# Causal attention without mask products on TensorE, its diagonal masked on VectorE and GpSimd, with two PSUM banks for the maxima and three for the exponentials

## The chip, the cores and the metric

The kernel runs on one core of one Trainium2 chip. The metric is the device time of one execution in microseconds (us), the median of several runs. A core has five engines that run side by side and meet only through semaphores: TensorE (PE, matrix products into PSUM), VectorE (DVE), ScalarE (ACT), GpSimd (POOL) and SyncE (SP, which here only issues DMAs). Each engine takes its instructions strictly in the order of the program.

## The reference

The model has four layers, each an attention or mixing part and a feed-forward part. The change touches one function, which serves layers 0 and 1. In layer 0 it computes, for 1024 tokens, 256 features and 16 heads of 16:

```python
scores = jnp.einsum('bhqd,bhkd->bhqk', qn, kn) / jnp.sqrt(jnp.asarray(hd, x.dtype))
causal = jnp.tril(jnp.ones((C, C), bool))
scores = jnp.where(causal, scores, jnp.finfo(scores.dtype).min)
w = jax.nn.softmax(scores, axis=-1)
a = jnp.einsum('bhqk,bhkd->bhqd', w, v)
```

Layer 1 has the same causal softmax over its own queries, keys and values, from four plain projections. A query may see the keys up to its own position; the rest of the scores count as minus infinity.

## The kernel before

`attention_stage` runs once for layer 0 (its tiles are named at0...) and once for layer 1 (at1...). The 16 heads are worked in four groups of four. Queries and keys lie in stacks of 96 rows (six slots of 16 features, the bf16 parts of an fp32 number), so that one bf16 product of 96 rows gives a score at near fp32 precision. Two passes are made over the scores of a group.

**The maxima.** For each head, the 8 query tiles of 128 queries are multiplied with the keys in chunks of up to 512 keys. `MAX_CHUNKS` lists 12 chunks a head: tile qt has a chunk of the keys 0 to 511 (or up to its own end), and from qt = 4 on a second one. The widths are, in order, 128, 256, 384, 512, then for qt = 4 to 7 always 512 followed by 128, 256, 384, 512. The chunk that holds a tile's own keys is on the diagonal: 8 of the 12. PE writes the product (line 581) into one of `SB` banks of PSUM and, on the diagonal, adds a second product of a constant 128x128 matrix (`m.above`, -1e30 above the diagonal) with the identity (line 584). DVE takes the row maximum of a bank in one TENSOR_REDUCE (line 711). After 12 chunks five small DVE operations (lines 716 to 720) split the negated maximum into three bf16 parts; PE turns them (line 592, eight small products, `max_rows`) and ACT copies them into three further rows of the query stack (line 661, `place_max`).

**The exponentials.** With the 99 rows the product of keys and queries (line 608) yields scores less their row's maximum, transposed: 128 keys by up to 512 queries. `STEPS` lists 12 steps, (query half, key tile): four of half 0 with widths 512, 384, 256, 128, then eight of half 1 with widths 512 five times, 384, 256, 128. Each step has one unit per head, so a group has 48 units, 32 of them on the diagonal (the first four and the last four steps); these get a mask product too (line 611). PE writes a unit into one of `TB` banks, ACT takes the exponential into one of eight slots of `probs` (line 675), and PE multiplies it with the values of the four heads (line 627, `values`), 8 instructions a step in fp32. GpSimd copies the values of a group, tile by tile, into `vg` (line 701). ACT copies each half of the result out (line 665).

**What sets the order.** The maxima of group 0 run alone, at the start. Then `group(g)` weaves, on PE, the 48 units of group g with the 48 chunks of group g+1: after unit u come the chunks `CHUNKS_AFTER[u]` and, six units after a head's last chunk, its `max_rows`; the values of step s come after the last unit of step s+1. The last group has no chunks beside it and may use all five banks. PE waits at each chunk until the chunk `SB` places ahead of it has been reduced, and at each unit until the unit `TB` places ahead has been exponentiated:

```python
if not (first and n < SB):
    pe.wait_ge(s_red, g * NMAX + n - SB + 1)
...
behind = TB if u < TB else banks
pe.wait_ge(exp_done, g * NEXP + u - behind + 1)
```

Groups 1 and 2 are one body in a hardware loop (`Fori`) on PE and ACT, and on DVE groups 1 to 3 are. At the end of the stage an output stage follows behind a barrier of all engines.

## Time and profile before

| | us |
|---|---|
| median of 3 runs | 1100.17 (1099.32 to 1102.05) |
| the profiled execution | 1099.4 |
| its span | 1097.5 |
| attention of layer 0, maxima of group 0 alone | 90.5 to 123.0 |
| attention of layer 0, groups 0, 1, 2 (first exponential of each) | 124.17, 161.90, 200.57 |
| attention of layer 0, last group | 238.79 to 260.5 |

The attention of layer 1 repeats this from 404.6 to 574.5. The two take 340 of the 1097.5 us.

How to read it: "busy" is the sum of an engine's work; instructions of one engine may overlap by the latency of their pipeline, so start to start is shorter than the duration shown. A row of the timeline gives the start, the time from the first start to the last end of a run of like instructions, and in brackets the idle time ahead and what ended it. "<-issue" is idle time that nothing in the profile explains. PEclk is the granted clock of TensorE as a share of 2.4 GHz.

### The profile page before, as it was taken

How to read it: one execution, taken by the hardware profiler on the slowest of the kernel's cores; microseconds unless marked ns; L12 is line 12 of the kernel's file. 1: busy time of each engine (PE TensorE's matmuls, PEld its weight loads, DVE VectorE, ACT ScalarE, POOL GpSimd, SP SyncE). 2: the span in 40 equal slices, each digit the busy share in tenths (PEclk: the TensorE clock that was granted, in tenths of full speed). 3: DMA queues.
4: the chain of work that ended last, by engine and by line, in shares of the span. 5: the costliest groups of instructions: out<-in, count | busy, mean ns of one | idle time of the engine just before them, and what ended most of it. 6: DMA issues, size and time to landing. Idle time of an engine off the chain costs nothing. (4 is left out here: it accounts for less than half of the span.)

```text
span 1097.5 us, 15089 instructions
## 1 busy us (share of the span) xinstructions
PE 852.9 (78%) x4786; PEld 544.2 (50%) x4786; DVE 653.3 (60%) x1493; ACT 443.0 (40%) x869; POOL 127.0 (12%) x153
## 2 busy tenths in 40 slices
PE   2447899899499787999996897237569999938797
PEld 2332333344388653344335687224336666627586
DVE  5888777643764577867706687305327762155475
ACT  4131476676431332767684542214112222123453
POOL 0632000000100040000000000100410000140053
PEclk9865699999799785999998898658879999969798
DMA  7016200000000355000000000793111111130001
GB/s 249 12 59 205 87 1 1 1 1 1 1 1 1 126 189 159 1 1 1 0 1 1 1 1 1 245 388 131 53 43 48 47 40 48 36 99 0 1 1 39
DMA packets 46261, 63.72 MB, mean 58 GB/s; under 512 B 8566, under 2 KB 31734, under 8 KB 46198
## 3 DMA queue, kind: packets, MB, share of 16 engines
q1 hardware_dynamic: 44662, 58.71, 16.2%
q0 software_dynamic: 1536, 4.20, 1.1%
q8 instruction: 36, 0.59, 0.2%
q14 instruction: 27, 0.22, 0.1%
HBM read 47.23 MB, written 15.47 MB: 57 GB/s over the span
## 5 line engine op out<-in xcount | busy, mean ns | idle before, releaser
L711 DVE TENSOR_REDUCE at1mx<-at1scores 128x1 f32<-128x512 f32 (+1 forms) x192 | 97.2, 552 | 33.2 <-PE at1scores L584 18.3
L711 DVE TENSOR_REDUCE at0mx<-at0scores 128x1 f32<-128x512 f32 (+1 forms) x192 | 96.9, 552 | 33.2 <-PE at0scores L584 18.2
L675 ACT ACTIVATE at0probs<-at0scores 128x512 f32<-128x512 f32 (+3 forms) x192 | 84.8, 507 | 33.9 <-PE at0scores L611 17.7
L675 ACT ACTIVATE at1probs<-at1scores 128x512 f32<-128x512 f32 (+3 forms) x192 | 84.8, 507 | 33.9 <-PE at1scores L611 17.7
L965 PE MATMUL f2ps<-gu_raw,f2xT_b 128*128 x184 | 84.9, 605 | 1.0 <-ACT f2xT_b L1041 0.6
L1046 ACT ACTIVATE f2sg<-f2ps 128x512 f32<-128x512 f32 x31 | 18.5, 597 | 134.4 <-PE f2ps L965 102.9
L581 PE MATMUL at1scores<-ks,qs 96*128 (+2 forms) x192 | 64.8, 377 | 8.3 <-DMA ks<-scratch 4.6
L581 PE MATMUL at0scores<-ks,qs 96*128 (+2 forms) x192 | 64.8, 377 | 7.4 <-DMA ks<-scratch 3.6
L1135 DVE TENSOR_TENSOR f2h<-f2sg,f2ps 128x512 f32<-128x512 f32 x31 | 21.3, 686 | 79.7 <-ACT f2sg L1046 59.7
L608 PE MATMUL at0scores<-qs,ks 99*128 (+4 forms) x192 | 59.2, 336 | 9.9 <-ACT at0probs L675 6.3
L608 PE MATMUL at1scores<-qs,ks 99*128 (+4 forms) x192 | 59.1, 336 | 9.9 <-ACT at1probs L675 6.3
L965 PEld LDWEIGHTS f2ps<-gu_raw,f2xT_b 128*128 128x128 f32 x184 | 35.6, 195 | 36.9 <-issue 35.8
L608 PEld LDWEIGHTS at1scores<-qs,ks 99*128 99x128 bf16 (+1 forms) x192 | 18.2, 97 | 56.1 <-ACT at1probs L675 25.0
L608 PEld LDWEIGHTS at0scores<-qs,ks 99*128 99x128 bf16 (+1 forms) x192 | 18.2, 98 | 56.0 <-ACT at0probs L675 25.0
L994 PE MATMUL f2ps<-dn_raw,f2hT 128*128 x184 | 43.5, 379 | 0.0
L627 PE MATMUL at0ps_v<-at0probs,at0vg 128*32 128x512 f32 (+3 forms) x384 | 41.2, 497 | 0.0
L627 PE MATMUL at1ps_v<-at1probs,at1vg 128*32 128x512 f32 (+3 forms) x384 | 41.2, 497 | 0.0
L581 PEld LDWEIGHTS at1scores<-ks,qs 96*128 96x128 bf16 (+1 forms) x192 | 19.3, 103 | 32.4 <-DVE at1mx L711 17.1
L581 PEld LDWEIGHTS at0scores<-ks,qs 96*128 96x128 bf16 (+1 forms) x192 | 19.4, 103 | 31.9 <-DVE at0mx L711 17.2
L994 PEld LDWEIGHTS f2ps<-dn_raw,f2hT 128*128 128x128 f32 x184 | 33.2, 190 | 3.6
L1187 POOL DMA_INDIRECT gu_raw<-slots_out,f2slot_i x16 | 15.4, 962 | 159.0 <-DMA slots_out<-f2y 154.4
L1660 PE MATMUL rec_ps<-x4hi,wp2hi 128*128 128x512 f32 x16 | 7.3, 458 | 33.6 <-PEq L112 33.6
(401 smaller groups left out, 1972.3 us busy)
## 6 DMA issues: line engine op xcount, KB each, us to landing
gu_raw<-in_L_ffn_w_gate_up SPq DMA_DIRECT2D x8, 1024.0 KB, 13.6
scratch<-parts SPq DMA_DIRECT2D x8, 768.0 KB, 4.1
qs<-scratch SPq DMA_DIRECT2D x48, 128.0 KB, 2.7
ks<-scratch SPq DMA_DIRECT2D x48, 128.0 KB, 2.6
dn_raw<-in_L_ffn_w_down SPq DMA_DIRECT2D x8, 512.0 KB, 12.2
slots_in<-zero SPq DMA_DIRECT2D x1, 2944.0 KB, 16.4
f2x_in<-slots_in SPq DMA_DIRECT2D x23, 128.0 KB, 2.1
slots_out<-f2y SPq DMA_DIRECT2D x23, 128.0 KB, 1.7
```

What stands on the lines that cost most here:

```text
L581: ins = pe.matmul(o, qs[0:STK, g, j, qt * P:qt * P + P], ks[0:STK, g, j, c * CH:c * CH + n_keys], start=True, stop=not diag)
L608: ins = pe.matmul(unit_bank(u, last)[:, 0:n], ks[0:ROWS, g, j, kt * P:kt * P + P], qs[0:ROWS, g, j, lo:lo + n], start=True, stop=not diag)
L627: ins = pe.matmul(ps_v[32 * j:32 * j + 32, qc, CH - n:CH], vg[:, kt, j, :], probs[:, u % NP, 0:n], start=(kt == 0), stop=last)
L675: act.activation(probs[:, u % NP, 0:n], unit_bank(u, last)[:, 0:n], ACT.Exp, scale=HD ** -0.5)\
L711: dve.tensor_reduce(mx[:, qt, ch:ch + 1], ps_s[:, n % SB, 0:n_keys], AX.X, ALU.max).then_inc(s_red, 1)
L965: ins = pe.matmul(o, xT_b[:, a % 2, k, :], w, start=(k == 0), stop=(k == KD - 1))
L994: ins = pe.matmul(ps[:, 6, 0:D], hT[:, b % 2, f, :], w, start=(f == 0), stop=(f == FT - 1))
L1046: act.activation(sg[:, u % 2, :], ps[:, u % 2, :], ACT.Silu).then_inc(sgs, 1)
L1135: dve.tensor_tensor(h[:, u % 2, :], sg[:, u % 2, :], ps[:, 2 + u % 2, :], ALU.mult).then_inc(hs, 1)
L1187: pool.indirect_dma_start(y_back[:, i, t, :], None, ys[:, :], bass.IndirectOffsetOnAxis(ap=slot_i[:, i, t:t + 1], axis=0))\
L1660: ins = pe.matmul(ps[:, n, :], w[b][:, k, f * P:f * P + P], m.xp[a][:, k, c * CH:c * CH + CH], start=start, stop=stop)
```

## The change

The two mask products go. DVE masks on the diagonal while it takes the maximum: `tensor_tensor_reduce` adds `later` (zero, and -1e30 above the diagonal in its last 128 columns) to the bank, writes the sum back to PSUM and takes the maximum. That is two instructions on DVE, the operation and the read of its accumulator. GpSimd sets the part of a diagonal unit above the diagonal to zero after the exponential (`affine_select` on 128x128 of `probs`), and the values wait for that. GpSimd no longer copies the values: PE reads them from `v_all`. GpSimd makes `later` at the start of the stage, and DVE waits for it. The loops of PE, ACT and DVE are written out. `SB, TB` becomes 2, 3.

```diff
-    SB, TB = 3, 2
+    SB, TB = 2, 3
...
-                diag = c == qt // 4
-                o = ps_s[:, n % SB, 0:n_keys]
-                ins = pe.matmul(o, qs[0:STK, g, j, qt * P:qt * P + P], ks[0:STK, g, j, c * CH:c * CH + n_keys],
-                                start=True, stop=not diag)
-                if diag:
-                    ins = pe.matmul(ps_s[:, n % SB, n_keys - P:n_keys], m.above[:], m.identb[:], start=False, stop=True)
-                ins.then_inc(s_full, 1)
+                pe.matmul(ps_s[:, n % SB, 0:n_keys], qs[0:STK, g, j, qt * P:qt * P + P],
+                          ks[0:STK, g, j, c * CH:c * CH + n_keys], start=True, stop=True).then_inc(s_full, 1)
...
-                if diag:
-                    ins = pe.matmul(unit_bank(u, last)[:, 0:P], m.identb[:], m.above[:], start=False, stop=True)
...
-                if s < 4 or (qc == 1 and kt >= 4):
-                    pe.wait_ge(v_ready, g * T + kt + 1)
...
-                    pe.wait_ge(exp_done, g * NEXP + u + 1)
-                    ins = pe.matmul(ps_v[32 * j:32 * j + 32, qc, CH - n:CH], vg[:, kt, j, :], probs[:, u % NP, 0:n],
+                    if u in DIAGONAL:
+                        pe.wait_ge(masked, g * len(DIAGONAL) + DIAGONAL.index(u) + 1)
+                    else:
+                        pe.wait_ge(exp_done, g * NEXP + u + 1)
+                    ins = pe.matmul(ps_v[32 * j:32 * j + 32, qc, CH - n:CH], v_all[:, g, kt, j, :], probs[:, u % NP, 0:n],
...
+            pool.memset(later[:], 0.0).then_inc(mask_made, 1)
+            pool.wait_ge(mask_made, 1)
+            pool.affine_select(later[:, CH - P:CH], later[:, CH - P:CH], [[-1, P]], ALU.is_ge, NEG, base=0,
+                               channel_multiplier=1).then_inc(mask_made, 1)
             for g in range(GROUPS):
...
+                for n, u in enumerate(DIAGONAL):
+                    pool.wait_ge(exp_done, g * NEXP + u + 1)
+                    pool.affine_select(probs[:, u % NP, 0:P], probs[:, u % NP, 0:P], [[1, P]], ALU.is_ge, 0.0, base=0,
+                                       channel_multiplier=-1).then_inc(masked, 1)
...
-                dve.tensor_reduce(mx[:, qt, ch:ch + 1], ps_s[:, n % SB, 0:n_keys], AX.X, ALU.max).then_inc(s_red, 1)
+                if ch == qt // 4:
+                    dve.tensor_tensor_reduce(ps_s[:, n % SB, 0:n_keys], ps_s[:, n % SB, 0:n_keys], later[:, CH - n_keys:CH], 1.0, -3.0e38,
+                                             ALU.add, ALU.max, mx[:, qt, ch:ch + 1]).then_inc(s_red, 1)
+                else:
+                    dve.tensor_reduce(mx[:, qt, ch:ch + 1], ps_s[:, n % SB, 0:n_keys], AX.X, ALU.max).then_inc(s_red, 1)
...
+            dve.wait_ge(mask_made, 2)
             c.step(dve.memset(mx[:], -3.0e38))
```

What this makes of the order at three places. First PE at the start of the maxima pass of group 0, in layer 0 (line 581 is a chunk, line 584 its mask; `s_red` is DVE's count of reduced chunks). Before:

```order
L581 MATMUL at0scores<-ks,qs 128x128 [waits stacked_ones0,stacked0]
L584 MATMUL at0scores<-identb,above 128x128
L581 MATMUL at0scores<-ks,qs 128x256
L584 MATMUL at0scores<-identb,above 128x128
L581 MATMUL at0scores<-ks,qs 128x384
L584 MATMUL at0scores<-identb,above 128x128
L581 MATMUL at0scores<-ks,qs 128x512 [waits at0_s_red]
```

And of the changed kernel:

```order
L581 MATMUL at0scores<-ks,qs 128x128 [waits stacked_ones0,stacked0]
L581 MATMUL at0scores<-ks,qs 128x256
L581 MATMUL at0scores<-ks,qs 128x384 [waits at0_s_red]
L581 MATMUL at0scores<-ks,qs 128x512 [waits at0_s_red] x2
L581 MATMUL at0scores<-ks,qs 128x128 [waits at0_s_red]
```

The mask rows are gone, and the first wait for DVE stands at the third chunk, where it stood at the fourth.

Second DVE, from its first instruction of the stage to the end of the first head. Before:

```order
L728 MEMSET at0mx 128x16
L711 TENSOR_REDUCE at0mx<-at0scores 128x1 [waits at0_s_full,at0_chain]
L711 TENSOR_REDUCE at0mx<-at0scores 128x1 [waits at0_s_full] x11
L716 TENSOR_REDUCE at0nm<-at0mx 128x8 [waits at0_s_red]
L717 CAST at0mst<-at0nm 128x8 [waits at0_chain]
```

The first rows of the changed kernel's DVE:

```order
L730 MEMSET at0mx 128x16 [waits at0_mask_made]
L709 ISA at0scores,at0mx<-at0scores,at0later 128x128 [waits at0_s_full,at0_chain]
L709 ISA at0mx 128x1
L709 ISA at0scores,at0mx<-at0scores,at0later 128x256 [waits at0_s_full]
L709 ISA at0mx 128x1
L709 ISA at0scores,at0mx<-at0scores,at0later 128x384 [waits at0_s_full]
L709 ISA at0mx 128x1
L709 ISA at0scores,at0mx<-at0scores,at0later 128x512 [waits at0_s_full]
L709 ISA at0mx 128x1
L712 TENSOR_REDUCE at0mx<-at0scores 128x1 [waits at0_s_full]
```

Eight of the twelve reductions of a head are now a pair, and the first instruction waits for GpSimd.

Third GpSimd, over the whole stage of layer 0. Before:

```order
L701 COPY at0vg<-v_all 128x128 x8
L701 COPY at0vg<-v_all 128x128 [waits at0_pv_done] x24
```

```order
L690 MEMSET at0later 128x512
L692 ISA [waits at0_mask_made]
L692 AFFINE_SELECT at0later<-at0later 128x128
L697 AFFINE_SELECT at0probs<-at0probs 128x128 [waits at0_exp_done] x128
```

32 copies that nobody waited for long have become 128 selections between ACT and PE, and a load of code stands ahead of the mask for which DVE waits.

## Rows read from the trace of the kernel before

**Rows 1.** The page: busy time of the engines, share of the span, instructions
```profile
PE 852.9 (78%) x4786; PEld 544.2 (50%) x4786; DVE 653.3 (60%) x1493; ACT 443.0 (40%) x869; POOL 127.0 (12%) x153
```

**Rows 2.** Busy time by stretch of layer 0's attention: maxima alone, groups 0 to 3
```profile
core 0: us, PE busy (x) PEld busy (x) DVE busy (x) ACT busy (x) POOL busy (x), PEclk, DMA share, GB/s
90.50:123.00 32.50, 26.16 (x113) 9.85 (x113) 26.61 (x68) 4.20 (x5) 1.94 (x8) 0.50 0.57 180
161.90:200.50 38.60, 35.12 (x289) 15.41 (x289) 27.89 (x68) 26.96 (x54) 2.29 (x8) 1.00 0.01 1
238.80:260.00 21.20, 20.87 (x174) 7.88 (x172) 0.00 (x0) 19.51 (x51) 0.00 (x0) 1.00 0.00 1
```

**Rows 3.** Tile at0scores: masks (ns min/median/max), then who waited for it (us, times)
```profile
L584 PE MATMUL at0scores<-identb,above x128: 219/219/315, 90.6 to 234.1; 128*128 128x128 bf16 x128
...
  PEld at0scores L608: 25.0, 46
```

**Rows 4.** DVE by form, layer 0's attention: count, busy us, mean ns
```profile
L711 DVE TENSOR_REDUCE at0mx<-at0scores 128x1 f32<-128x512 f32 x96 | 64.1, 686 | 19.2 <-PE at0scores L581 12.8 <-PE at0scores L584 4.8
L711 DVE TENSOR_REDUCE at0mx<-at0scores 128x1 f32<-128x128 f32 x32 | 9.2, 286 | 10.3 <-PE at0scores L584 9.9
L1397 DVE TENSOR_TENSOR f0h<-f0sg,f0ps_u 128x512 f32<-128x512 f32 x16 | 11.0, 689 | 28.7 <-ACT f0sg L1323 28.7
```

**Rows 5.** Timeline of DVE, maxima alone, second head: start, length, what, idle before
```profile
96.94 0.17 DVE L716 TENSOR_REDUCE at0nm<-at0mx 128x8 f32<-128x16 f32 x1
...
97.85 1.78 DVE L711 TENSOR_REDUCE at0mx<-at0scores 128x1 f32<-128x128 f32 x4
100.42 4.07 DVE L711 TENSOR_REDUCE at0mx<-at0scores 128x1 f32<-128x512 f32 x8 [0.79 <-PE at0scores L581]
104.53 0.17 DVE L716 TENSOR_REDUCE at0nm<-at0mx 128x8 f32<-128x16 f32 x1
```

**Rows 6.** Timeline of PE, the same head
```profile
98.19 0.61 PE L581 MATMUL at0scores<-ks,qs 96*128 96x512 bf16 x1 [0.62 <-DVE at0mx L711]
...
98.84 1.01 PE L592 MATMUL at0ps_m<-identb,at0mst 128*3 128x128 bf16 x8
99.78 0.71 PE L581 MATMUL at0scores<-ks,qs 96*128 96x512 bf16 x2
```

**Rows 7.** Timeline of PE, start of group 2, full clock
```profile
200.66 0.38 PE L608 MATMUL at0scores<-qs,ks 99*128 x1
200.88 0.22 PE L611 MATMUL at0scores<-above,identb 128*128 128x128 bf16 x1
200.93 0.33 PE L581 MATMUL at0scores<-ks,qs 96*128 x1
```

**Rows 8.** Timeline of a step without diagonal, group 2, all engines
```profile
217.21 1.07 PE L627 MATMUL at0ps_v<-at0probs,at0vg 128*32 128x512 f32 x8
...
218.71 0.60 ACT L675 ACTIVATE at0probs<-at0scores 128x512 f32<-128x512 f32 x1 [1.74 <-PE at0scores L608]
...
222.38 1.09 ACT L675 ACTIVATE at0probs<-at0scores 128x512 f32<-128x512 f32 x2 [1.02 <-PE at0scores L608]
```

**Rows 9.** Timeline of ACT, last group
```profile
238.79 4.71 ACT L675 ACTIVATE at0probs<-at0scores 128x512 f32<-128x512 f32 x12
...
259.90 0.60 ACT L665 ACTIVATE oT<-at0ps_v 128x512 f32<-128x512 f32 x1 [0.49 <-PE at0ps_v L627]
```

**Rows 10.** GpSimd: its copies, its slowest 128x512 form, and its code load (ns min/median/max, start)
```profile
L701 POOL COPY at0vg<-v_all 128x128 f32<-128x128 f32 x32 | 8.8, 293 | 142.2 <-PE at0ps_v L627 138.6 <-issue 3.6
L378 POOL TENSOR_TENSOR parts<-rotraw,parts 128x512 f32<-128x512 f32 x3 | 7.5, 2508 | 0.0
...
L377 POOLq MODIFY_POOL_CONFIG  x2: 11/11/11, 24.4 to 24.4; - x2
...
35.65 1.50 POOL L377 TENSOR_TENSOR parts<-rotraw,parts 128x512 f32<-128x512 f32 x1 [21.65 <-DVE rotraw L319]
```

**Rows 11.** Clock of TensorE in a stretch of the output stage
```profile
270.00:280.00 10.00, 6.82 (x41) 5.61 (x41) 9.42 (x20) 1.74 (x5) 0.00 (x0) 1.00 0.00 0
```

More of the change, by code:

```diff
@@ L544, in attention_stage @@
     pv_done, pv_evac = (sem(nc, ctx, tag + x) for x in ("_pv_done", "_pv_evac"))
-    v_ready = sem(nc, ctx, tag + "_v_ready")
     chain = sem(nc, ctx, tag + "_chain")
+    mask_made = sem(nc, ctx, tag + "_mask_made")
+    masked = sem(nc, ctx, tag + "_masked")
+    DIAGONAL = [u for u in range(NEXP) if STEPS[u // GH][1] * P >= STEPS[u // GH][0] * CH]
     NP = 8
-    SB, TB = 3, 2
+    SB, TB = 2, 3
     with ExitStack() as tmp:
@@ L555, in attention_stage @@
         probs = sb("probs", [P, NP, CH])
-        vg = sb("vg", [P, T, GH, 32])
         mx = sb("mx", [P, T, 2])
@@ L560, in attention_stage @@
         mst = sb("mst", [P, GH, T, 4], BF16)
+        later = sb("later", [P, CH])
         scores_ps = pb("scores", [P, SB + TB, CH])
@@ L606, in scores @@
                 n = (qc + 1) * CH - lo
-                diag = kt * P >= qc * CH
-                ins = pe.matmul(unit_bank(u, last)[:, 0:n], ks[0:ROWS, g, j, kt * P:kt * P + P], qs[0:ROWS, g, j, lo:lo + n],
-                                start=True, stop=not diag)
-                if diag:
-                    ins = pe.matmul(unit_bank(u, last)[:, 0:P], m.identb[:], m.above[:], start=False, stop=True)
-                ins.then_inc(st_full, 1)
+                pe.matmul(unit_bank(u, last)[:, 0:n], ks[0:ROWS, g, j, kt * P:kt * P + P], qs[0:ROWS, g, j, lo:lo + n],
+                          start=True, stop=True).then_inc(st_full, 1)
             def values(g, s, first):
@@ L652, in _ @@
             group(0, True, first=True)
-            with pe.Fori(1, GROUPS - 1) as g:
+            for g in range(1, GROUPS - 1):
                 group(g, True)
@@ L689, in _ @@
             group(0, first=True)
-            with act.Fori(1, GROUPS - 1) as g:
+            for g in range(1, GROUPS - 1):
                 group(g)
@@ L695, in _ @@
         def _(pool):
+            pool.memset(later[:], 0.0).then_inc(mask_made, 1)
+            pool.wait_ge(mask_made, 1)
+            pool.affine_select(later[:, CH - P:CH], later[:, CH - P:CH], [[-1, P]], ALU.is_ge, NEG, base=0,
+                               channel_multiplier=1).then_inc(mask_made, 1)
             for g in range(GROUPS):
-                for kt in range(T):
-                    if g > 0:
-                        pool.wait_ge(pv_done, (g - 1) * NST + STEPS.index((NC - 1, kt)) + 1)
-                    pool.tensor_copy(vg[:, kt, :, :], v_all[:, g, kt, :, :]).then_inc(v_ready, 1)
+                for n, u in enumerate(DIAGONAL):
+                    pool.wait_ge(exp_done, g * NEXP + u + 1)
+                    pool.affine_select(probs[:, u % NP, 0:P], probs[:, u % NP, 0:P], [[1, P]], ALU.is_ge, 0.0, base=0,
+                                       channel_multiplier=-1).then_inc(masked, 1)
         @block.vector
@@ L726, in maxima @@
                         split_max(g, n // PER_HEAD)
+            dve.wait_ge(mask_made, 2)
             c.step(dve.memset(mx[:], -3.0e38))
-            maxima(0)
-            with dve.Fori(1, GROUPS) as g:
+            for g in range(GROUPS):
                 maxima(g)
```

## The prediction

> **What bounds the kernel now.** I read the page first: PE leads with 78% [rows 1], but that is a mean over many stages. The change touches only the two attentions, 340 of 1097.5 us, so I read those by stretch, then the timeline inside each stretch, and the reader is to see three regimes in [rows 2].
>
> Maxima alone, 32.5 us: PE is granted 0.50 of its clock, 1.2 GHz. DVE is busy 26.6 us and sets the pace: eight reductions run in 4.07 us without a pause longer than the view merges [rows 5], where their lengths, 686 ns for 512 columns down to 286 for 128 [rows 4], sum to 4.7 us, so they overlap. A head takes 104.53 - 96.94 = 7.59 us: 0.91 for the split of the maxima, 1.78 for four reductions, 0.79 idle, 4.07 for eight. The idle stretch is PE's: the eight turning products stand between the fourth chunk and the fifth, and the fifth starts 99.78 - 98.84 = 0.94 us after the first of them [rows 6].
>
> Groups with the next group's maxima beside them, 37.7, 38.7 and 38.2 us: PE 35.1, DVE 27.9, ACT 27.0 busy of 38.6 [rows 2]. PE is nearest to the bound, and much of its busy time is latency, because its queue stops at each wait. Units waited for an exponential 25.0 us in a whole attention [rows 3]. A full step takes 222.38 - 218.71 = 3.67 us, 1.0 of it the values, and ACT idles 1.02 ahead of the next step [rows 8].
>
> The last group, 21.7 us from 238.79 to 260.50 [rows 9]: ACT is busy 19.5 of 21.2 and PE 20.9 [rows 2]; ACT leads.
>
> **Maxima alone, term 1.** Removed: 32 masks an attention here. They are behind DVE, so they are worth nothing. Added: with two banks a chunk may start only when the chunk two places ahead is reduced. One turn of a bank of 512 columns at 1.2 GHz is product 0.61 [rows 6], reduction 0.686 [rows 4], and 0.05 and 0.03 for the two semaphores (98.19 less 98.14, where the reduction of 286 ns that began at 97.85 ended; the start of a product to that of its reduction at 99.78 and 100.42 is 0.64, less 0.61): 1.38 us for two chunks. In the second part of a head chunks 5, 7, 9 and 11 are all full and all in the same bank, so that part takes four turns, 5.5 us, in place of 4.07. The first four reductions are diagonal pairs; with 0.10 for the read behind each they take 2.44 in place of 1.78. The turning products now end later relative to them, 2.39 us after the head's first reduction, and the fifth reduction starts at 3.03, not 2.57. Then 3.03 + 3 x 1.38 = 7.17 for the eleventh, 7.76 to 8.55 for the twelfth, 0.95 to the next head: 9.5 in place of 7.6 a head, 1.9 x 4 = 7.6. With a cheaper read it is 6.6. I take 7.2 an attention, 14.4 for both, between 12 and 18. The 0.50 clock stays: PE does less than now, in a stretch where it is not raised even so. ACT's table load and the first exponential simply follow later.
>
> **The mask, term 2.** DVE now waits for GpSimd's memset, code load and selection. The trace has one such load, at 24.4, with GpSimd's next instruction at 35.65, but that one waited for DVE to the end [rows 10]. So the load takes 0 to 11.2 us; neither end is nearer, and I take the middle, 5.6, plus 0.3 for the mask itself in both attentions: 5.9 in all, between 0.3 and 11.5. The load stands in layer 0 only. The Trainium skill (GPSIMD Engine Reference, Instruction dispatch) gives about 6 us for the first call after a load; no row here shows its length, and with it the term would be 6.3.
>
> **Groups with maxima beside them, term 3.** Removed: 64 masks a group. A mask costs PE what it delays the next product, 200.93 - 200.88 = 0.05 us [rows 7], not its 219 ns [rows 3]: 3.5 us a group. A third bank for units removes most waits for exponentials. Added: the accumulator pairs and the missing bank on the maxima's side. No row shows a pair. Its operation has the form of a two-input operation with one input in PSUM, 689 ns for 512 columns against 686 for the reduction [rows 4], so I give it the reduction's time. The read is bounded below by nothing (it flows behind the operation) and above by a small dependent operation, about 0.2 start to start (0.91 for the five of a split [rows 5] is 0.18 each), behind a tail of 0.15 that is no longer overlapped (286 ns for 128 columns less 133). With 32 pairs a group that is 0 to 32 x 0.35 = 11 us on a DVE that is busy 27.9 of 38.6. I take 0.10 and half of the tail, as the nearest row, the reductions among themselves, shows operations that overlap.
>
> I walked the 48 units of a group with these prices, tail not overlapped at first. A turn of a full bank at 2.4 GHz is 0.05 + 0.38 + 0.03 + 0.69 = 1.15 for two chunks. One step as a sample, unit 24 with its five chunks (384 and 512 diagonal, 512, 128 diagonal, 512): first chunk at 0.25 and reduced at 1.43, second reduced at 2.25, third starts 1.48 and is reduced at 2.97, fourth starts 2.30, fifth starts at 3.02 behind the third, values 3.24 to 4.24. So 4.24 us where 3.67 is measured [rows 8]. The narrow steps win what the full ones lose: they have few chunks, no mask and no wait for a third bank. The twelve steps sum to 38.5. With the tail half overlapped it is about 37.7, against a measured mean of 38.2. I take -0.5 a group, -3 for six, between -12 (the pair is free) and +12 (0.1 more on about twenty pairs a group in the chain of DVE). GpSimd's selections hide here: the values of a step come over 1 us after its last exponential.
>
> **Last group, term 4.** No maxima. GpSimd's selection lies between the last exponential of a diagonal step and the values: a copy of the same size takes 0.29 [rows 10], with two semaphores 0.35 to 0.4. ACT has four units ahead; that hides it in the 512 steps, and leaves about 0.3 in seven or eight diagonal steps, less 0.05 to 0.1 for each mask gone. +2 an attention, +4, between 0 and 6. The tail of 0.49 in front of the last copy-out [rows 9] grows with it. GpSimd's former copies are not missed.
>
> **Loops written out.** Group 0 is written out already and takes 37.7 against 38.7 and 38.2. This is inside term 3's range, and I give it nothing of its own.
>
> **A rule that would change the sum.** In the trace two reductions start less than their length apart (eight in 4.07 us, 4.7 of lengths [rows 5]), so a DVE operation here does not wait for the one ahead to drain. The Trainium skill (VectorE: DVE Perf Modes, The DRAIN you can't avoid) says that the next operation cannot issue before the pipeline is empty. By that rule each pair pays the whole tail and the whole read, which is the second rival below; the trace disagrees for reductions and shows no pair.
>
> **The sum.** 1099.4 + 14.4 + 5.9 - 3 + 4 = 1120.7; the profiled execution lies 0.8 below the median, so 1121. Low end: 1099.4 + 12 + 0.3 - 12 + 0 = 1100. High end with all terms at their worst: 1099.4 + 18 + 11.5 + 12 + 6 = 1147.
>
> **Rivals.** (A) Faster: PE is the bound and stays it. If the pair is free and PE finds DVE always in time, each group gains its masks, 3.5, and a third of its waits for exponentials (25.0 over four groups, so 6 a group), less what the missing bank costs: 4.5 a group, 27 for six. 1099.4 + 12.3 - 27 + 0 = 1085. For it: PE has 35.1 of 38.6 busy and DVE 27.9. Against: the turn of two banks, which in a full step is longer than the step's own work.
>
> (B) Slower: the pair does not overlap and DVE becomes the bound. With 0.3 a pair over the reduction in place of 0.10, DVE needs about 27.9 + 32 x 0.45 = 42 a group against 38.2. Term 1 grows to 17.4, term 3 to +27: 1154. It decides from about 0.25 a pair. For it: the dependent small operations of the split; against: the overlap of the reductions.
>
> (C) GpSimd is slow at the selection. It is 0.29 for a copy of 128 columns; the slowest form in the trace takes 2.51 for 512 [rows 10], 0.63 for 128. At 1.0 us each the 32 selections of the last group take 32 us, more than its 21.7: +10 each attention, and +2 in the other groups: 1121 + 20 + 12 = 1153. It decides from about 0.5 us.
>
> (D) The clock falls in the groups, since PE does a tenth less. Against: at 0.68 busy it is still granted 1.00 in the output stage [rows 11]. If it fell, PE would need some 50 us a group: over 1180.
>
> That the change doesn't do what it says can be left out: the order shows the masks gone.
>
> **Chances.** Forecast 0.66, A 0.12, B 0.12, C 0.07, D 0.03. The forecast's own range is 1100 to 1147. Without B and C that would leave out 0.34, so the range reaches up to them, 1155; below it ends at 1098, a little past the terms' low end, since the way to A is through it. A, D and some tails, 0.2, are left out. A measurement of this kernel can tell 0.3%, 3.3 us, from no change. Faster by more than that takes A, and the low end of term 3 with a free code load: 0.15. Within it: 0.07. Slower: 0.78.
>
> **What would show it.** Right: the maxima alone take 39 to 40 us in both attentions, at 0.50, with PE waiting for DVE at nearly every chunk; in layer 0 DVE's first reduction starts some 6 us later; a group takes 36 to 40 us, its full steps over 4 and its narrow ones under 2, ACT and PE waiting for DVE; the last group takes 23 to 24 us. Wrong: a read over 0.25 us or an operation over 0.75 at 512 columns (B), selections over 0.5 us (C), a group below 35 us (A), or no gap ahead of DVE in layer 0.

## The result and the profile after

The changed kernel takes 1114.36 us (1113.63 to 1116.14) where the kernel before takes 1100.61 beside it on the same chip: a ratio of 1.0127, 95% interval 1.0109 to 1.0145. It is slower by 13.8 us. The forecast was 1121, which is 20.8 over the 1100.17 it started from, and the time lies in its range. The profiled span grew from 1097.5 to 1112.8 us.

The page of the changed kernel, busy time by engine, answers to [rows 1]:

```profile
PE 836.3 (75%) x4274; PEld 504.0 (45%) x4274; DVE 669.4 (60%) x1749; ACT 436.1 (39%) x869; POOL 183.1 (16%) x349
```

PE has 512 instructions and 17 us of work less, and yet the kernel is slower. The page alone would suggest a gain.

The stretches of layer 0's attention, and the one behind it, as in [rows 2]: maxima alone, groups 0, 1 and 2, the last group, then the 141.7 us up to the attention of layer 1. Columns: stretch, us, busy time and instructions of PE, PEld, DVE, ACT, POOL, granted clock, share of DMA, GB/s.

```profile
91.50:133.40 41.90, 25.88 (x85) 7.98 (x86) 30.23 (x104) 5.37 (x6) 0.81 (x2) 0.50 0.47 143
133.40:173.00 39.60, 35.60 (x225) 11.63 (x224) 29.14 (x98) 25.90 (x55) 9.01 (x32) 0.90 0.00 1
173.00:210.30 37.30, 32.66 (x225) 11.08 (x224) 29.36 (x100) 25.54 (x55) 9.00 (x32) 1.00 0.01 1
210.30:247.70 37.40, 32.80 (x226) 11.02 (x223) 29.35 (x100) 25.64 (x55) 9.00 (x32) 1.00 0.00 1
247.70:270.00 22.30, 21.22 (x143) 6.61 (x141) 0.00 (x0) 20.16 (x51) 8.96 (x32) 1.00 0.01 1
...
270.00:411.70 141.70, 112.06 (x601) 93.76 (x601) 92.63 (x199) 46.53 (x89) 17.56 (x12) 0.93 0.15 49
```

From here on "alone" is the time from PE's first chunk to the first exponential, with ACT's table load, and a group is the time from its first exponential to that of the next. The time of PE's first chunk is read to 0.1 us, so "alone" can be off by 0.04. Where the time went:

| us | before | after | difference |
|---|---|---|---|
| start to PE's first chunk | 90.5 | 91.5 | +1.0 |
| alone, layer 0 / 1 | 33.67 / 33.66 | 41.88 / 41.73 | +8.2 / +8.1 |
| group 0 | 37.73 / 37.70 | 39.58 / 39.85 | +1.9 / +2.2 |
| group 1 | 38.67 / 38.66 | 37.39 / 37.39 | -1.3 / -1.3 |
| group 2 | 38.22 / 38.22 | 37.40 / 37.40 | -0.8 / -0.8 |
| last group | 21.71 / 21.71 | 22.22 / 22.22 | +0.5 / +0.5 |
| between the two attentions | 144.1 | 141.7 | -2.4 |
| after them | 523.0 | 522.5 | -0.5 |

The two attentions together grew by 17.2 us. The stretches around them were not edited and vary by themselves: PE's first chunk starts between 90.4 and 92.5 us in the thirteen kernels of this document.

Most of the loss stands in one place, the maxima alone; group 0 adds 1.9 and 2.2. The second head of the maxima alone on DVE, the like of [rows 5] (start, length, what, idle before and what ended it):

```profile
100.76 0.17 DVE L717 TENSOR_REDUCE at0nm<-at0mx 128x8 f32<-128x16 f32 x1
...
103.10 0.73 DVE L709 CUSTOM_DVE_ANT_0 at0scores<-at0scores,at0later 128x512 f32<-128x512 f32 x1
103.75 0.14 DVE L709 DVE_READ_ACCUMULATOR2_ANT at0mx<- 128x1 f32 x1
104.58 0.69 DVE L712 TENSOR_REDUCE at0mx<-at0scores 128x1 f32<-128x512 f32 x1 [0.69 <-PE at0scores L581]
105.19 0.29 DVE L709 CUSTOM_DVE_ANT_0 at0scores<-at0scores,at0later 128x128 f32<-128x128 f32 x1
105.40 0.14 DVE L709 DVE_READ_ACCUMULATOR2_ANT at0mx<- 128x1 f32 x1
105.98 0.69 DVE L712 TENSOR_REDUCE at0mx<-at0scores 128x1 f32<-128x512 f32 x1 [0.44 <-PE at0scores L581]
...
107.37 0.69 DVE L712 TENSOR_REDUCE at0mx<-at0scores 128x1 f32<-128x512 f32 x1 [0.30 <-PE at0scores L581]
...
108.76 0.69 DVE L712 TENSOR_REDUCE at0mx<-at0scores 128x1 f32<-128x512 f32 x1 [0.17 <-PE at0scores L581]
...
110.15 0.17 DVE L717 TENSOR_REDUCE at0nm<-at0mx 128x8 f32<-128x16 f32 x1
```

And PE in the second part of that head, where from the second pair of products on each comes after a wait for DVE:

```profile
103.94 0.71 PE L581 MATMUL at0scores<-ks,qs 96*128 96x512 bf16 x2
105.33 0.82 PE L581 MATMUL at0scores<-ks,qs 96*128 96x512 bf16 x2 [0.68 <-DVE at0mx L712]
106.72 0.93 PE L581 MATMUL at0scores<-ks,qs 96*128 96x512 bf16 x2 [0.57 <-DVE at0mx L712]
108.12 1.14 PE L581 MATMUL at0scores<-ks,qs 96*128 96x512 bf16 x2 [0.47 <-DVE at0mx L712]
```

The full reductions start at 104.58, 105.98, 107.37 and 108.76, 1.39 us apart, each after a wait for PE, while PE waits for DVE. Neither is busy throughout: the turn of a bank sets the pace, and a head takes 9.39 us. The accumulator's read begins before its operation ends (103.75, where the operation that began at 103.10 lasts 0.73).

### The profile page after: what moved, and what is told of

Its sections match the earlier page's. It is cut to its first block and busy times, and to the rows that moved or that the text cites. A ratio compares the mean times of both kernels' runs of the same rounds, so it can differ in the third digit from the quotient of the medians.

```text
span 1112.8 us, 13084 instructions
## 1 busy us (share of the span) xinstructions
PE 836.3 (75%) x4274; PEld 504.0 (45%) x4274; DVE 669.4 (60%) x1749; ACT 436.1 (39%) x869; POOL 183.1 (16%) x349
## 3 DMA queue, kind: packets, MB, share of 16 engines
q1 hardware_dynamic: 44662, 58.71, 16.1%
## 5 line engine op out<-in xcount | busy, mean ns | idle before, releaser
L581 PE MATMUL at1scores<-ks,qs 96*128 96x512 bf16 (+1 forms) x192 | 69.9, 386 | 27.1 <-DVE at1mx L712 10.7
L581 PE MATMUL at0scores<-ks,qs 96*128 96x512 bf16 (+1 forms) x192 | 69.7, 385 | 27.0 <-DVE at0mx L712 10.8
L709 DVE CUSTOM_DVE_ANT_0 at1scores<-at1scores,at1later 128x128 f32<-128x128 f32 (+3 forms) x128 | 61.8, 501 | 13.7 <-PE at1scores L581 13.1
L709 DVE CUSTOM_DVE_ANT_0 at0scores<-at0scores,at0later 128x128 f32<-128x128 f32 (+3 forms) x128 | 61.8, 501 | 13.7 <-PE at0scores L581 13.1
L1136 DVE TENSOR_TENSOR f2h<-f2sg,f2ps 128x512 f32<-128x512 f32 x31 | 21.3, 686 | 80.0 <-ACT f2sg L1047 59.9
L604 PE MATMUL at1scores<-qs,ks 99*128 99x512 bf16 (+3 forms) x192 | 56.7, 342 | 4.3 <-ACT qs L655 1.7
L604 PE MATMUL at0scores<-qs,ks 99*128 99x512 bf16 (+3 forms) x192 | 56.5, 340 | 4.3 <-ACT qs L655 1.7
L712 DVE TENSOR_REDUCE at1mx<-at1scores 128x1 f32<-128x512 f32 x64 | 44.2, 690 | 18.3 <-PE at1scores L581 17.4
L712 DVE TENSOR_REDUCE at0mx<-at0scores 128x1 f32<-128x512 f32 x64 | 44.1, 690 | 18.2 <-PE at0scores L581 17.3
L621 PE MATMUL at0ps_v<-at0probs,v_all 128*32 128x512 f32 (+3 forms) x384 | 44.1, 506 | 0.0
L621 PE MATMUL at1ps_v<-at1probs,v_all 128*32 128x512 f32 (+3 forms) x384 | 44.1, 506 | 0.0
## 6 DMA issues: line engine op xcount, KB each, us to landing
gu_raw<-in_L_ffn_w_gate_up SPq DMA_DIRECT2D x8, 1024.0 KB, 13.5
```

Source lines behind the costliest of these rows:

```text
L581: pe.matmul(ps_s[:, n % SB, 0:n_keys], qs[0:STK, g, j, qt * P:qt * P + P], ks[0:STK, g, j, c * CH:c * CH + n_keys], start=True, stop=True) ...
L604: pe.matmul(unit_bank(u, last)[:, 0:n], ks[0:ROWS, g, j, kt * P:kt * P + P], qs[0:ROWS, g, j, lo:lo + n], start=True, stop=True).then_inc( ...
L621: ins = pe.matmul(ps_v[32 * j:32 * j + 32, qc, CH - n:CH], v_all[:, g, kt, j, :], probs[:, u % NP, 0:n], start=(kt == 0), stop=last)
L709: dve.tensor_tensor_reduce(ps_s[:, n % SB, 0:n_keys], ps_s[:, n % SB, 0:n_keys], later[:, CH - n_keys:CH], 1.0, -3.0e38, ALU.add, ALU.max, ...
L712: dve.tensor_reduce(mx[:, qt, ch:ch + 1], ps_s[:, n % SB, 0:n_keys], AX.X, ALU.max).then_inc(s_red, 1)
L1136: dve.tensor_tensor(h[:, u % 2, :], sg[:, u % 2, :], ps[:, 2 + u % 2, :], ALU.mult).then_inc(hs, 1)
```

## The experiments

Every number of a stretch below is that of layer 0 unless two are given. "Groups" are groups 1 and 2, which run at a clock of 1.00 throughout.

**The banks put back, in the changed kernel.**

```diff
-    SB, TB = 2, 3
+    SB, TB = 3, 2
```

> The changed kernel with the banks of before, three for the maxima and two for the exponentials. Theory (the missing bank lengthens the maxima that run alone; in the groups it is paid back by the third bank for units): the stretch from PE's first chunk to the first exponential, 41.9 us in the changed kernel and 33.7 before, falls to about 35.5 (the mask at the start, 1.8, is left); the groups, 37.4 now, rise to 37.5 to 38.5; in all about 8 to 12 us less than the changed kernel, 1103 to 1107. Rival (the accumulator pair on DVE is what costs): the maxima alone stay at 40 or more, the time stays above 1110.

Measured: 1091.06 us, ratio 0.9906 (0.9889 to 0.9923). Alone 34.97, groups 35.41 and 35.41. The maxima alone came as expected. The groups did not: they were expected to rise to 37.5 to 38.5, and they fell by 2.0. The swap of banks costs 1114.4 - 1091.1 = 23 us, and all the rest of the change gains 9. It costs 6.9 alone and 2.0 in each group: the third bank is worth more to the maxima than to the exponentials in both places. Group 1 of this kernel, busy time, then the waits of PE's queue (us in all, times, longest), and the same waits in the changed kernel:

```profile
164.70:200.10 35.40, 31.80 (x227) 10.99 (x225) 28.94 (x100) 26.18 (x55) 9.10 (x32) 1.00 0.01 1
```

```profile
PEld at0scores L604 <- ACT at0probs L669: 13.5, 26, 1.4
...
PEld at0scores L604 <- issue: 1.6, 2, 0.8
...
PEld at0scores L581 <- DVE at0mx L709: 1.7, 5, 0.4
...
PEld at0scores L581 <- DVE at0mx L712: 0.9, 2, 0.6
```

```profile
PEld at0scores L581 <- DVE at0mx L709: 7.6, 18, 0.6
PEld at0scores L604 <- ACT at0probs L669: 5.0, 9, 0.8
PEld at0scores L604 <- issue: 4.5, 7, 0.8
PEld at0scores L581 <- DVE at0mx L712: 4.2, 8, 0.8
```

With three banks for the maxima PE waits 2.6 us for DVE and 13.5 for ACT; with two it waits 11.8 for DVE and 5.0 for ACT. The sum hardly moves, 16.1 and 16.8. PE's queue has one wait exchanged for the other. What grew ahead of the exponentials' products is idle time that nothing in the profile explains, from 1.6 to 4.5 us; so the rows show where the 2.0 us of a group stand, but not what holds PE there.

**The banks swapped alone, in the kernel before.**

```diff
-    SB, TB = 3, 2
+    SB, TB = 2, 3
```

> The kernel before with two banks for the maxima and three for the exponentials, and nothing else. Theory (bank): the maxima alone take 33.7 + 6.5 to 8 us in each attention, as in the changed kernel, with the masks on PE making it a little longer; the groups 37 to 39: in all 1112 to 1120. Rival (pair): without pairs the maxima alone stay within 1 us of 33.7 and the time within 3 us of 1100.

Measured: 1124.25 us, ratio 1.021 (1.0193 to 1.0227). Alone 40.90 (+7.2), groups 39.74 and 39.48 (+1.1, +1.3). So the cost of the banks in the maxima alone does not come from the pair: with plain reductions and masks on PE it is the same 7.

**One bank fewer for the exponentials, in the changed kernel.**

```diff
-    SB, TB = 2, 3
+    SB, TB = 2, 2
```

> The changed kernel with two banks for the maxima and two for the exponentials, the fifth not allocated (the last group rotates through four). It asks what the third bank for units gives. Prediction's own view (waits for exponentials are a large part of a group, so a third bank is worth 1 us or more a group): groups 0 to 2 at 38.5 to 39.5 where the changed kernel has 37.4. Rival (behind maxima with two banks, PE waits for DVE anyway, and the third bank for units is worth nothing): groups within 0.3 of 37.4, the time within 3 us of the changed kernel's 1114.

Measured: 1125.69 us, ratio 1.0221 (1.0192 to 1.025). Groups 40.36 and 38.95, where the changed kernel has 37.39 and 37.40. The third bank of the exponentials is worth 3.0 and 1.5 us a group, so the rival, that it is worth nothing, falls; 38.5 to 39.5 had been expected, and group 1 lies above that. Who waited for `at0scores` here, and in the changed kernel, over the whole attention of layer 0:

```profile
  PEld at0scores L604: 38.4, 71
```

```profile
  PEld at0scores L604: 25.6, 46
```

The forecast's claim that this bank "removes most waits for exponentials" is too strong: here the bank removes a third of them.

**All five banks for the maxima while they run alone.** No unit exists then, so the exponentials' banks are free.

```diff
+        def chunk_bank(n, alone):
+            return scores_ps[:, n % (SB + TB), :] if alone else ps_s[:, n % SB, :]
...
+                banks = SB + TB if first else SB
+                if not (first and n < banks):
+                    pe.wait_ge(s_red, g * NMAX + n - banks + 1)
```

> The changed kernel, but the maxima of group 0, which run alone, rotate through all five banks; in the groups two and three as in the changed kernel. Theory (bank): the maxima alone fall from 41.9 to about 35, the groups stay at 37.4: 14 us less than the changed kernel, about 1100, as fast as before or a little less. Rival (pair): no more than 2 us come back, since DVE is the bound with its pairs.

Measured: 1096.2 us, ratio 0.9967 (0.9948 to 0.9986). Alone 32.49 and 32.02, under the 33.67 of the kernel before, groups 37.42 and 37.40 as in the changed kernel. This takes the loss of the maxima alone away, 9.4 and 9.7 us, and 18.2 us of the time. Expected were about 35 us alone and 14 us in all, so it gives more.

**Plain reductions in the changed kernel.** The mask of the maxima is left out, and with it the wait for it.

```diff
-                if ch == qt // 4:
+                if False:
                     dve.tensor_tensor_reduce(...)
...
-            dve.wait_ge(mask_made, 2)
```

> The changed kernel with the plain row maximum in place of the pair, and no wait for the mask at the start. The mask in the maxima is left out; it stands in the exponentials. Theory (bank): the maxima alone fall by the wait for the mask, 1.9, and by what the reads put on the chain of a head, 0.3 to 0.5 a head: from 41.9 to about 38.5; the groups lose 0.5 to 2 us each: in all 7 to 16 us less than the changed kernel, 1098 to 1107. Rival (pair is the whole cost): maxima alone at 34 and the groups at 35 or less: below 1092.

Measured: 1107.55 us, ratio 1.006 (1.0044 to 1.0077). Alone 40.14 in both layers, where 38.5 was expected; groups 36.61 and 36.59. So the pair and the wait for the mask cost 1.7 alone in layer 0, of which the later start of DVE is about 1, and 0.8 a group, and without them the maxima alone are still 6.5 over the kernel before.

**The loops written out, in the kernel before.**

```diff
-            with pe.Fori(1, GROUPS - 1) as g:
+            for g in range(1, GROUPS - 1):
...
-            with act.Fori(1, GROUPS - 1) as g:
+            for g in range(1, GROUPS - 1):
...
-            maxima(0)
-            with dve.Fori(1, GROUPS) as g:
+            for g in range(GROUPS):
```

> The kernel before with its hardware loops written out, nothing else. Theory (the loops cost what groups 1 and 2 take over group 0, about 0.5 to 1.5 us each): groups 1 and 2 at 37 to 38, 1095 to 1099. Rival (the loops are free): groups stay at 38.7 and 38.2, 1100.

Measured: 1093.37 us, ratio 0.9931 (0.9909 to 0.9953). Groups 36.70 and 36.68 where the kernel before has 38.67 and 38.22; alone 33.68. Four groups lose 1.5 to 2.0 each, 7 us in all, a little more than the 0.5 to 1.5 expected. ACT in the step of 128 columns in group 1, in this kernel and in the kernel before:

```profile
171.40 0.45 ACT L675 ACTIVATE at0probs<-at0scores 128x128 f32<-128x128 f32 x2 [1.01 <-PE at0scores L611]
172.06 0.45 ACT L675 ACTIVATE at0probs<-at0scores 128x128 f32<-128x128 f32 x2 [0.21 <-PE at0scores L611]
```

```profile
170.20 0.45 ACT L675 ACTIVATE at0probs<-at0scores 128x128 f32<-128x128 f32 x2 [1.09 <-PE at0scores L611]
170.95 0.50 ACT L675 ACTIVATE at0probs<-at0scores 128x128 f32<-128x128 f32 x2 [0.30 <-PE at0scores L611]
```

The instructions are the same, and each exponential lasts 0.27 to 0.28 in both; the second pair comes 0.66 us after the first, and 0.75 in the loop. So this turn through the semaphores of PE and ACT costs 0.09 more inside the loop. The loss is spread over the body: in group 1 it is 0.9 us by the 17th exponential, 1.5 by the 47th, and 2.0 at the end. Which engine's loop carries it was not separated.

**The exponentials' mask on GpSimd, on top of the loops.** This is the changed code of `unit`, `values` and GpSimd's block, as the diff of the change shows it, so GpSimd's copies of the values go with it.

```diff
+                    pool.affine_select(probs[:, u % NP, 0:P], probs[:, u % NP, 0:P], [[1, P]], ALU.is_ge, 0.0, base=0,
+                                       channel_multiplier=-1).then_inc(masked, 1)
```

> Loops written out, and the mask of the exponentials moved from PE to GpSimd (the maxima keep their mask products, three and two banks). Theory: 32 masks of 0.055 us less a group, 1.8, and shorter turns of the units' banks: groups 1 to 2 us below the loops alone; the last group 0.5 longer (22.2 against 21.7): 1088 to 1094. Rival (GpSimd stands in the chain): groups as long as with the loops alone or longer, last group up by 2.

Measured: 1087.16 us, ratio 0.99 (0.9873 to 0.9927). Groups 35.76 and 35.75, 0.9 less than with the loops alone; last group 22.22, +0.5. What the mask gives and what the copies give was not separated.

**The maxima's mask as a pair, on top of the loops.**

```diff
+                if ch == qt // 4:
+                    dve.tensor_tensor_reduce(...)
```

> Loops written out, and the mask of the maxima moved from PE to DVE's pair (the exponentials keep their mask products, three and two banks). Theory: the maxima alone are DVE's, and grow by the wait for the mask, about 1, and by the reads, to about 35; the groups gain on PE what they lose on DVE, within 1 us of the loops alone: in all within 3 us of the loops alone. Rival (the pair is dear): groups over 39, in all 6 us or more above the loops alone.

Measured: 1090.6 us, ratio 0.9918 (0.9891 to 0.9945). Alone 34.98 (+1.3), groups 36.15 and 36.12 (-0.6). Of the 1.3 alone, 1.0 is DVE's first reduction, which starts 1.52 us after PE's first chunk and not 0.50, behind the mask; the pairs are the rest. In a group the mask product on PE costs more than the pair on DVE; alone, where DVE sets the pace and PE's mask is hidden, it is the other way round. With both masks moved the groups are 35.41: the two gains of 0.9 and 0.6 nearly add up.

**Each selection made twice, in the changed kernel,** the second waiting for the first.

```diff
+                    pool.wait_ge(twice, g * len(DIAGONAL) + n + 1)
+                    pool.affine_select(probs[:, u % NP, 0:P], probs[:, u % NP, 0:P], [[1, P]], ALU.is_ge, 0.0, base=0,
+                                       channel_multiplier=-1).then_inc(masked, 1)
```

> The changed kernel with each of GpSimd's selections done twice, the second waiting for the first: 0.35 us more between a diagonal unit's exponential and its values. Theory (hidden in the groups, open in the last group, where one selection cost 0.5): groups within 0.3 of 37.4, the last group from 22.2 to 24 or 25; 1118 to 1121. Rival (GpSimd is close to being the bound in the groups too): groups up by 1 us or more each, above 1124.

Measured: 1137.62 us, ratio 1.034 (1.0323 to 1.0357). Groups 38.92 and 38.92 (+1.5), last group 29.0 from its first exponential at 251.1 to the end of the last copy-out at 280.1 (+6.8). The theory was wrong in both places: it held the groups at 37.4 and the last group at 24 or 25. The rival came, that GpSimd is close to being the bound in the groups too. GpSimd there, then PE's wait for it in the last group of this kernel and of the changed one:

```profile
254.76 0.29 POOL L698 TENSOR_SCALAR_AFFINE_SELECT at0probs<-at0probs 128x128 f32<-128x128 f32 x1
255.12 0.29 POOL L701 TENSOR_SCALAR_AFFINE_SELECT at0probs<-at0probs 128x128 f32<-128x128 f32 x1
255.37 0.29 POOL L698 TENSOR_SCALAR_AFFINE_SELECT at0probs<-at0probs 128x128 f32<-128x128 f32 x1
```

```profile
PEld at0ps_v L622 <- POOL at0probs L701: 7.7, 18, 0.5
```

```profile
PEld at0ps_v L621 <- POOL at0probs L697: 1.3, 5, 0.4
```

GpSimd needs 0.61 us a unit (254.76 to 255.37), more than ACT, which starts ten wide units in 4.76 us and eight narrow ones in 2.06 in the changed kernel's last group. The values wait for GpSimd, and it becomes the bound of the diagonal steps. With one selection a unit PE hardly waits for it.

**Five banks alone, three and two in the groups.** The first and the fourth experiment together.

> All five banks for the maxima that run alone and three and two in the groups, the rest as in the changed kernel. Theory (the bank is missed in both stretches: alone by 8 us, in a group by 2): alone 32 to 32.5 us as with five banks before, groups 35.4 to 37 as with three and two: 1085 to 1088, faster than all so far. Rival (one of the two is a coincidence of phases): no better than 1091.

Measured: 1082.47 us, ratio 0.9842 (0.9821 to 0.9863). Alone 32.52 and 32.13, groups 35.42 and 35.42. The clock is 0.50 throughout the maxima alone here and 0.66 there in the fourth experiment, at the same 32.5 us, so it is the five banks that shorten them and not the clock. The maxima alone give 2.4 and 2.3 against the first experiment, and the first groups, 39.08 and 38.22, take 0.8 and 1.6 of it back. The profiled spans differ by 5.2 us; the remaining 3.0 lie outside the attentions, where nothing was edited. The medians differ by 8.6, and this profile is of the kernel's slowest run, so 2.3 us is what the profiles show of the edit itself.

**The mask where it is cheapest.** As the last, with PE's mask products and plain reductions for the maxima alone, and the pair only beside the exponentials. DVE's wait for `later` moves behind the first pass.

```diff
+                product = first and c == qt // 4
...
-                if ch == qt // 4:
+                if g > 0 and ch == qt // 4:
...
+                if g == 1:
+                    dve.wait_ge(mask_made, 2)
```

> Five banks for the maxima alone, three and two in the groups, and for the maxima that run alone the mask products on PE and plain reductions, since there PE has time and DVE does not; DVE waits for the mask only before group 1. Theory (with five banks DVE is the bound of that stretch, and pays for the wait and for 32 pairs): 32.5 and 32.1 us fall by the wait of 0.9 and by 32 reads of about 0.05 to 0.07, to 29 to 30.5; 1076 to 1080, 4 to 5 below five and three banks with pairs throughout (1082.5). Rival (at half clock the mask products make PE the bound there): no gain, 1082 to 1086.

Measured: 1079.92 us, ratio 0.9824 (0.98 to 0.9848), 20.5 us under the kernel before. It is the lowest median, but its interval overlaps that of the last experiment; 4 to 5 us under that one were expected, and 2.5 measured. Alone 30.81 and 31.19, a little over the 29 to 30.5 expected; groups 35.42 and 35.42. DVE in the second head:

```profile
98.40 5.66 DVE L721 TENSOR_REDUCE at0mx<-at0scores 128x1 f32<-128x128 f32 x12
104.10 0.17 DVE L726 TENSOR_REDUCE at0nm<-at0mx 128x8 f32<-128x16 f32 x1
```

Twelve reductions run in 5.66 us without a pause; before they took 1.78 + 0.79 + 4.07 = 6.64 [rows 5]. The gap of 0.79, PE's turning products, is covered as well. For part of this head TensorE was granted its full clock (0.73 on average from 99.0 to 107.0 us); the head takes 6.61 us. At 0.50, as in layer 1 and in the fourth head here, a head takes 6.77, and 6.88 with pairs in the last experiment.

The experiments as one table (us; alone, then groups 1 and 2, layer 0):

| | alone | groups |
|---|---|---|
| before | 33.67 | 38.67, 38.22 |
| + loops written out | 33.68 | 36.70, 36.68 |
| + loops and GpSimd | 33.62 | 35.76, 35.75 |
| + loops and pair | 34.98 | 36.15, 36.12 |
| + all three | 34.97 | 35.41, 35.41 |
| + all three and the banks (the change) | 41.88 | 37.39, 37.40 |

## Why the prediction was right, and where its sizes were off

**The maxima alone (term 1): right.** Forecast +7.2; measured +8.2 and +8.1, of which 0.9 and 0.8 are the wait for the mask, so 7.3 in both. The turn of a bank was put at 1.38 and is 1.39, a head at 9.5 and is 9.39. The kernel before with only the banks swapped shows +7.2, the changed kernel with five banks shows it gone. The clock stayed at 0.50, as said. In the second part of a head PE waits ahead of every second chunk, as its rows show.

**The mask (term 2): wrong.** Two sizes failed here. A load of GpSimd's code was taken at the middle of 0 to 11.2 us, 5.6. GpSimd in the changed kernel, and below the dots the row of the load itself:

```profile
91.69 0.52 POOL L690 MEMSET at0later<- 128x512 f32 x1 [3.60 <-issue]
92.45 0.29 POOL L692 TENSOR_SCALAR_AFFINE_SELECT at0later<-at0later 128x128 f32<-128x128 f32 x1 [0.24 <-POOL at0later L690]
...
L692 POOLq MODIFY_POOL_CONFIG  x2: 11/11/11, 92.4 to 92.4; - x2
```

The load stands between the two, and the selection starts 0.76 us after the memset does. In layer 1, where no load stands, it starts 0.67 after it (411.81 and 412.48), so the load takes some 0.09 us here, the low end of the range. DVE's first pair starts at 92.91, 1.45 us after PE's first chunk, where the first reduction came 0.50 after it. So code load and mask together cost 0.9 in layer 0, and the mask alone 0.8 in layer 1. The mask itself had been put at 0.3 for both attentions, and it is 1.6. By the figure of about 6 us that the Trainium skill (GPSIMD Engine Reference, Instruction dispatch) gives for the first call after a load, the selection would have come at about 98. This trace disagrees: the page's figure does not hold for this load, which follows one at the start of the program [rows 10]. Whether that earlier load is the reason, and whether this one had anything left to move, no run here shows.

**The groups (term 3): the sum close, its parts mis-sized.** Forecast -1.5 an attention over three groups; measured -0.25 and +0.1. Two parts cancel. The steady groups 1 and 2 gained 1.3 and 0.8, not 0.5. Within them the loops were given "nothing of its own" and are worth 1.5 to 2.0. The masks were put at 3.5 a group on PE, and taking them away gave 1.3 together with what replaces them (0.9 and 0.6 apart, and GpSimd's copies are in the 0.9). The banks take back 2.0. The step that was walked as a sample, unit 24 with its five chunks, was to take 4.24; ACT in the changed kernel, as in [rows 8]:

```profile
228.00 0.60 ACT L669 ACTIVATE at0probs<-at0scores 128x512 f32<-128x512 f32 x1 [1.70 <-PE at0scores L604]
...
231.79 1.08 ACT L669 ACTIVATE at0probs<-at0scores 128x512 f32<-128x512 f32 x2 [1.21 <-PE at0scores L604]
```

It takes 3.79 (before 3.67). The walk had priced a pair at 0.10 and a whole tail, and at most 0.04 was measured; that this is the difference was not shown apart. The direction of the walk holds: the five full steps of group 2 took 18.6 before (211.17 to 229.76) and take 19.3 now (220.57 to 239.84), and the seven others went from 19.6 to 18.1. The sign that was named, "full steps over 4 and its narrow ones under 2", did not come: the five take 3.85 on average, and of the others only one is under 2. Group 0 lost 1.9 and 2.2, which no term held. The changed kernel's first 10 us around its start, clock in the third column from the right:

```profile
132.20:142.20 10.00, 9.81 (x32) 2.50 (x32) 5.81 (x18) 6.23 (x12) 2.86 (x10) 0.53 0.01 2
```

TensorE is still at 1.2 GHz for most of them; by stretches of 2 us it is granted 0.50 until some 8 us into the group, and 0.50 only in the first 2 us of it in the kernel before. At half the clock these 8 us hold less work. The changed kernel with the banks put back shows how much, in one and the same code. Its group 0 starts at 126.5 in layer 0 and at 434.7 in layer 1:

```profile
133.30:135.30 2.00, 2.00 (x10) 0.67 (x7) 0.64 (x1) 1.07 (x4) 0.57 (x2) 0.50 0.00 0
135.30:137.30 2.00, 1.80 (x16) 0.54 (x14) 1.59 (x8) 0.81 (x4) 0.94 (x4) 0.97 0.00 0
...
434.70:439.10 4.40, 4.23 (x13) 1.36 (x12) 3.50 (x11) 3.36 (x8) 1.53 (x6) 0.50 0.00 0
439.30:441.30 2.00, 1.93 (x14) 0.37 (x12) 1.25 (x4) 1.04 (x4) 0.61 (x3) 1.00 0.00 0
```

Half clock lasts until 8.9 us into the group in layer 0 and 4.5 in layer 1, and the group takes 38.24 and 36.59, where the groups at full clock take 35.41. That is about 0.3 us lost for each us at half clock. By this estimate the 8.2 us of the changed kernel cost some 2.1 to 2.6, and its group 0 is 2.2 over its groups 1 and 2: the clock is enough to account for group 0. What makes it rise sooner or later stays open.

**The pair: cheaper to sequence than feared.** Groups of instructions by form in the attention of layer 0 (count, busy us, mean ns), the second and third rows with no counterpart in [rows 4]:

```profile
L697 POOL TENSOR_SCALAR_AFFINE_SELECT at0probs<-at0probs 128x128 f32<-128x128 f32 x128 | 36.0, 292 | 140.2 <-ACT at0probs L669 138.8
L709 DVE CUSTOM_DVE_ANT_0 at0scores<-at0scores,at0later 128x512 f32<-128x512 f32 x32 | 22.6, 706 | 1.7 <-PE at0scores L581 1.7
...
L709 DVE DVE_READ_ACCUMULATOR2_ANT at0mx<- 128x1 f32 x128 | 18.0, 141 | 0.0
```

The operation is 706 ns for 512 columns, forecast 689. The read is 141 ns long, but it begins before its operation ends, and the next operation begins with it where its bank is full. The first pairs of layer 0 on DVE:

```profile
92.91 0.30 DVE L709 CUSTOM_DVE_ANT_0 at0scores<-at0scores,at0later 128x128 f32<-128x128 f32 x1
93.13 0.14 DVE L709 DVE_READ_ACCUMULATOR2_ANT at0mx<- 128x1 f32 x1
93.13 0.46 DVE L709 CUSTOM_DVE_ANT_0 at0scores<-at0scores,at0later 128x256 f32<-128x256 f32 x1
```

With three banks the 32 pairs of a stretch alone cost 1.3 us with the wait for the mask, at most 0.04 each. With five banks, where DVE hardly pauses, a head takes 6.88 us with its eight pairs and 6.61 to 6.77 without them, 0.01 to 0.03 a pair. Forecast were 0.10 and half a tail. That disposes of rival B, 0.3 a pair. The rule that the prediction set against the trace, that the next operation cannot issue before the pipeline is empty (the Trainium skill, VectorE: DVE Perf Modes, The DRAIN you can't avoid), is contradicted for pairs as it was for reductions. The same section of the Trainium skill adds an exception, that a next operation which is not held back starts earlier, and the rows agree with that: the second operation starts at 93.13, before the first, 92.91 and 0.30 long, has ended.

**The last group (term 4): right in sign, a quarter of the size.** Forecast +2, measured +0.5 in both layers. The selections wait for ACT, and PE waits 1.3 us for them in the whole group. The wait for the last values grew by about as much as the group: 1.08 us ahead of the last copy-out, where it was 0.49 [rows 9].

```profile
269.37 0.60 ACT L659 ACTIVATE oT<-at0ps_v 128x512 f32<-128x512 f32 x1 [1.08 <-PE at0ps_v L621]
```

**The sum.** Forecast +14.4 + 5.9 - 3 + 4 = +21.3. Measured in the spans: +1.0 before the attentions, +8.5 and +8.7 in them, -2.4 between, -0.5 after, +15.3. The 6.0 us between the two are, to 0.1: the code load -5.6, the last groups -3.0, the stretches outside -1.9, and against them the maxima alone with the mask +1.6 and the other groups +2.8. The forecast is nearer than its terms, and that is luck: errors of 15 us in all cancel to 6. What was no luck is the direction and its cause, the turn of the banks in the maxima alone.

**The stretch between the attentions,** where nothing was edited, gave 2.4 us with a clock of 0.93 in place of 0.89. It varies from kernel to kernel with that clock: 144.1 at 0.89 in the kernel before and in the changed one with plain reductions, 142.3 at 0.90 with the loops written out, 141.3 at 0.93 in the fastest. What sets the clock there is not known; none of the change's mechanisms reaches into it.

**The rivals.** A needed the pair nearly free, which it is, and the bank's turn harmless, which it is not: without the swap its direction holds, at 1091. It got there by the wrong sum, though: the masks gave 1.3 a group and not 3.5, and the loops, which it left out, more than they. B fell with the pair. C was priced at 1.0 us a selection, 10 us a last group; with 0.61 a unit it already costs 6.8 there, so the mechanism is real and dearer than written, but a selection takes 0.29. D did not come: groups 1 and 2 run at 1.00 with PE busy 32.7 of 37.3, and group 0's half clock is that of the maxima alone, carried on for 8.2 us in place of 2.2.

## What to carry to other kernels

When PSUM banks are shared out between two chains, work out the turn of a bank (product, reduction, two semaphores) over the number of banks, and compare it with the pace of the engine that empties them: here 1.39 us for two chunks, at half clock, against the 1.02 in which DVE reduces two (a quarter of 4.07 [rows 5]). A phase in which one chain runs alone need not keep the split of the mixed phase; give it all banks, and each phase the form of the mask that burdens the engine with time to spare. Measure the parts of a bundled change apart: this one held 9 us of gain under 23 of loss.

## What the hardware showed that was not expected

- Hardware loops on PE, ACT and DVE cost 1.5 to 2.0 us in a body of 38, spread over it; in the step compared above a handover between PE and ACT is 0.09 longer in the loop.
- A load of GpSimd's code ahead of the selection took some 0.09 us, where the program had loaded code earlier.
- The read of DVE's accumulator is 141 ns long, but a masked reduction costs only 0.01 to 0.03 us more than a plain one where DVE hardly pauses, and at most 0.04 with three banks in the maxima alone; the masked reduction itself takes 706, 561, 444 and 292 ns for 512, 384, 256 and 128 columns.
- GpSimd selects 128x128 in 292 ns, as long as its copy [rows 10].
- TensorE at half clock at the start of group 0 cost about 0.3 us for each us that it lasted: 2.8 for 8.9 us and 1.2 for 4.5, in the two layers of one kernel.
